# Scores in two orientations in the first four attention layers, transposed probabilities in the last

**Profile.** How to read it: one execution, slowest core, us unless ns; L and a number is a source line. 1 busy time by engine, 2 the same in 40 slices (tenths; PEclk the granted TensorE clock), 3 DMA queues, 4 the chain that set the end, 5 groups by cost and what they waited for, 6 DMA issues and landing times.

```text
span 486.9 us, 10644 instructions
## 1 busy us (share of the span) xinstructions
PE 441.7 (91%) x3650; PEld 302.1 (62%) x3650; DVE 343.4 (71%) x962; ACT 308.9 (63%) x839; POOL 77.9 (16%) x86
## 2 busy tenths in 40 slices
PE   1869899998999898998999989999899999999995
PEld 0446566764776576666766666676566666656663
DVE  0265877778988976579665898888766677567671
ACT  1223777758786868687777766775557645556651
POOL 0105500003700270101801009110001100000000
PEclk9997999999999999999999999999999999999999
DMA  8900000000000000000000000000000000000000
GB/s 280 380 1 2 1 2 2 1 2 1 1 2 1 3 2 1 1 1 2 1 2 1 1 1 2 1 2 2 1 1 1 2 2 0 1 1 3 1 12 11
DMA packets 2292, 8.97 MB, mean 18 GB/s; under 512 B 320, under 2 KB 1472, under 8 KB 1984
## 3 DMA queue, kind: packets, MB, share of 16 engines
q1 hardware_dynamic: 2240, 8.30, 4.6%
HBM read 8.04 MB, written 0.26 MB: 17 GB/s over the span
## 4 chain that ended last, share of the span: by engine, by line
PE 68%; DVE 11%; issue 9%; ACT 8%; DMA 1%; POOL 1%; SPq 0%; DVEq 0%; ACTq 0%
PE ps_t L507 16%; PE ps_o L527 13%; PE ps_s L499 9%; PE ps_s L488 7%; DVE neg_max L650 4%; PE ps_o L534 3%; ACT probs L815 3%; PE ps_g L560 2%; PE ps_p L603 2%; ACT probs_t L824 2%; PE ps_p L613 2%; PE ps_g L564 2%; PE ps_g L572 1%; PE ps_g L553 1%; PE ps_g L580 1%
## 5 line engine op out<-in xcount | busy, mean ns | idle before, releaser
L507 PEld LDWEIGHTS ps_t<-w_sb,probs 128*128 128x128 f32 x912 | 107.8, 141 | 62.2 <-ACT probs L815 28.5
L507 PE MATMUL ps_t<-w_sb,probs 128*128 128x128 f32 x912 | 140.6, 276 | 4.5 <-ACT probs_t L824 2.8
L815 ACT ACTIVATE probs<-biased,neg_max 128x256 f32<-128x256 f32 (+1 forms) x128 | 78.6, 614 | 79.6 <-DVE neg_max L662 79.2
L815 ACT ACTIVATE probs<-ps_s,neg_max 128x512 f32<-128x512 f32 x132 | 90.9, 689 | 59.6 <-DVE neg_max L650 58.2
L650 DVE TENSOR_REDUCE neg_max<-ps_s 128x1 f32<-128x512 f32 x132 | 89.1, 684 | 34.5 <-PE ps_s L499 34.3
L670 DVE COPY probs_t<-ps_t 128x512 f32<-128x512 f32 (+1 forms) x130 | 80.3, 618 | 0.6 <-issue 0.4
L917 POOL TENSOR_SCALAR q_split_heads<-q_all,col_sb 128x256 fp32r<-128x256 f32 x56 | 51.0, 932 | 148.1 <-DVE q_split_heads L741 148.1
L527 PE MATMUL ps_o<-probs_t,vals 128*8 128x128 f32 (+2 forms) x1312 | 67.2, 276 | 2.4 <-DVE attn_high L690 0.8
L824 ACT COPY probs_t<-ps_t 128x512 f32<-128x512 f32 (+1 forms) x130 | 67.3, 518 | 2.8 <-PE ps_t L507 2.8
L662 DVE CUSTOM_DVE_ANT_0 biased<-ps_s,neg_mask 128x512 f32<-128x512 f32 x64 | 43.8, 686 | 31.1 <-PE ps_s L488 31.1
L527 PEld LDWEIGHTS ps_o<-probs_t,vals 128*8 128x8 f32 (+2 forms) x1312 | 50.6, 111 | 15.8 <-issue 14.6
(11 more groups left out here) (118 smaller groups left out, 556.0 us busy)
## 6 DMA issues: line engine op xcount, KB each, us to landing
w_sb<-rest_w SPq DMA_DIRECT2D x1, 4096.0 KB, 18.0
vals<-early_w SPq DMA_DIRECT2D x1, 1344.0 KB, 8.8
ctx_sb<-ctx_t SPq DMA_DIRECT2D x1, 512.0 KB, 4.4
bv_sb<-bv_row SPq DMA_DIRECT2D x1, 512.0 KB, 18.5
w_sb<-first_w SPq DMA_DIRECT2D x1, 384.0 KB, 3.1
x<-x_t SPq DMA_DIRECT2D x1, 256.0 KB, 3.3
vals<-dist SPq DMA_DIRECT2D x1, 256.0 KB, 9.8
attn<-mask SPq DMA_DIRECT2D x1, 256.0 KB, 10.1
```

What stands on the lines that cost most here:

```text
L507: mm = pe.transpose(ps_t[:, u.n % 2, c * P:(c + 1) * P], probs[:, u.n % 3, c * P:(c + 1) * P], w("ident"))
L815: act.activation(probs[:, u.n % 3, 0:s.keys], src, ACT.Exp, bias=neg_max[:, u.n % 8:u.n % 8 + 1], scale=-1.0 if s.bias else 1.0, accum_out ...
```

**Old kernel.**

| | us |
|---|---|
| median of 3 executions (lowest to highest) | 490.36 (489.5 to 492.2) |
| the profiled execution's own time | 489.04 |
| its span in the profile | 486.9 |
| first scores product of layer s starts at | 36.09 |
| scores products of layer x, first to last start | 120.9 to 228.5 |

**Task.**

```python
# 0: one head of 128
x = softmax(q0(x) @ k0(ctx).T) @ v0(ctx) + x
# s: 16 heads of 8, keys are x itself (256), ALiBi bias -slope_h * |i - j|
x = layernorm(x + softmax(q @ k.T / sqrt(8) + bias) @ v @ Wo + bo)
# x: 16 heads of 8, keys from ctx (512)
x = layernorm(x + softmax(q @ k.T / sqrt(8)) @ v @ Wo + bo)
x = layernorm(x + (silu(a) * b) @ w3 + b3)        # a, b = split(x @ w12 + b12)
# 2: 16 heads of 8, keys and values from layernorm(ctx), queries from layernorm(x)
x = x + softmax(q @ k.T / sqrt(8)) @ v @ Wo + bo
x = x + silu(x @ W1 + b1) @ W2 + b2
# 3: 16 heads of 64, masked, keys and values from ctx
x = layernorm(x + where(mask, -inf, q @ k.T / sqrt(128)) softmaxed @ v @ Wfc + bfc)
```

**Modification.** In layers 0, s, x and 2 the probabilities are not transposed any more. The scores are made twice. Once with queries on the partitions (a "row"), for the row maxima only. These are split in a high and a low fp32r part and transposed for each group of four heads. Then once more with keys on the partitions (an "item": two heads, two chunks of 128 keys), where a product with two rows of ones, the last into the bank, adds the negated maxima, and ScalarE takes the exponential of 128 x 1024 straight into the form that the products with the values need. The sums of the probabilities come from columns of ones beside the values. Layer s gets stacked queries and keys in fp32r too, and its bias in the items from a product with the identity in bf16. The heads' queries are cut by DMA into a zeroed tile, where GpSimd and VectorE multiplied by masks; the stacked keys of x and 2 go through DRAM. Layer 3 keeps its rows, exponentials and transposes, and its value products take 256 columns (both halves of the queries). The value biases are folded into the output biases. The schedule is rebuilt: every step names what it comes after, and is placed by that.

```diff
-RING = 7
-FIRST_HEADS = {"s": 8, "x": 2, "2": 2, "3": 2}
+RING = 5
+R_BANKS, T_SLOTS = 2, 2
+TURN_LAG, TURNED_RING, PROBS_RING = 2, 8, 3
...
+def at(step, tick):
+    step.tick = max([tick] + [s.tick + (0 if s.eng == step.eng == "PE" else 1) for s in step.after])
+    STEPS.append(step)
...
+def glue(slot, tick, last):
+    b, layer = slot.b, slot.layer
+    first = [last] + last_glue
...
+        if (_s.layer, _s.b, _g) in QREADY:
+            _cur = max(_cur, QREADY[_s.layer, _s.b, _g].tick + MOVE_TICKS)
...
-            sp.dma_start(bv_sb, bv_rows.partition_broadcast(P)).then_inc(loaded, 16)
...
+            def row(r):
+                g, s = r.group, r.group.slot
+                to = ps_r[:, r.n % R_BANKS, :]
+                if r.n >= R_BANKS:
+                    pe.wait_ge(row_free, r.n - R_BANKS + 1)
...
+                    pe.matmul(to[:, 0:s.keys], q_heads[:, s.b, 4 * g.g + r.head, q], k_stack[s.layer][:, g.g, k],
+                              start=True, stop=True).then_inc(row_full, 1)
+
+            def turned_maxima(item):
+                g = item.args[0]
+                pe.wait_ge(split_done, 2 * g.n + 2)
...
+                        mm = pe.transpose(to[:, j * SQ + qt * P:j * SQ + (qt + 1) * P], maxima[:, 2 * qt + j, :], w("ident"))
+
+            def turned_scores(item):
+                g, hp, cc = item.args
+                s = g.slot
+                banks = [ps_t[:, 2 * (item.m % T_SLOTS) + c, :] for c in range(2)]
+                pe.wait_ge(constants, 4)
+                if s.layer == "s":
+                    for c in range(2):
+                        pe.matmul(banks[c], ident_b[:, :], dist_b[:, c, :].unsqueeze(1).to_broadcast([P, 2, SQ]),
+                                  start=True, stop=False)
...
+                        pe.matmul(banks[c], k_stack[s.layer][:, g.g, key:key + P],
+                                  q_heads[:, s.b, heads:heads + 2, :].rearrange("p h q -> p (h q)"),
+                                  start=s.layer != "s", stop=False)
+                pe.wait_ge(turn_free, g.shift.m + 1)
+                for c in range(2):
+                    at = 0 if s.layer == "0" else 64 * c + 32 * hp
+                    shift = shifts[at:at + 2, g.n % 2, :]
...
+                    mm = pe.matmul(banks[c], sign[at:at + 2, :].bitcast(F32R), shift, start=False, stop=True, tile_position=(at, 0))
+                mm.then_inc(turn_full, 1)
...
+            def value_products(v):
...
+                    for c in range(2):
+                        for i in range(4):
...
+                            mm = pe.matmul(o[32 * i:32 * (i + 1), high * SQ:(high + 1) * SQ],
+                                           v_head(s.layer, s.b * s.chunks + chunk, high * 4 + i, low),
+                                           p[:, c, i % 2, :], start=(g.g == 0 and chunk == 0), stop=final,
+                                           tile_position=(0, 32 * i))
...
+            dve.memset(q_heads[:, :, :, :].bitcast(F32), 0.0).then_inc(zeroed, 1)
+            dve.wait_ge(loaded, 16 * N_FIRST)
+            dve.wait_ge(constants, 1)
...
+                    else:
+                        ins = act.activation(to.rearrange("p c j q -> p (c j q)"), flat, ACT.Exp)
```

More of the change, by code:

```diff
@@ L34 @@
 H = 16
+V_WIDE = 8 * 48
 HD = P // H
@@ L121 @@
[L121 to L149, removed]
@@ L171, in q_stacks @@
[L171 to L193, removed]
@@ L196 @@
[L196 to L242, removed]
@@ L245, in ctx_norm @@
[L245 to L259, removed]
@@ L262, in keys3_steps @@
-def keys3_steps(chunks):
-    return [step for c in chunks for half in range(B)
-            for step in (("PE", "keys3", c, half), ("ACT", "keys3_bias", c, half))]
-def values3_steps():
-    return [step for half in range(2) for c in range(NC // P)
-            for step in (("PE", "values3", c, half), ("DVE", "values3_bias", c, half))]
-def load(t):
-    pv = tick(t - PV_LAG)
-    products = {"centre": 1, "variance": 1, "fc": 8}
-    glue = sum(products.get(step[1], 4) for _, step, _ in GLUE_AT[t] if step[0] == "PE")
-    return glue + (1 if pv and pv.n in GROUP_OF_END else 0)
@@ L313, with __init__ @@
-LAST_X = max(u.n for u in UNITS if u.slot.layer == "x")
-def program(nc, first_w, rest_w, early_w, cols, bv_rows, bv3_row, x_t, ctx_t, dist, mask, out):
+        self.groups = []
+class Group:
+    def __init__(self, slot, g, n):
+        self.slot, self.g, self.n = slot, g, n
+        self.t_items = []
+class Row:
+    def __init__(self, group, hp, qt, j):
+        self.group, self.hp, self.qt, self.j = group, hp, qt, j
+        self.head = 2 * hp + j
+class Turned:
+    def __init__(self, kind, *args):
+        self.kind, self.args = kind, args
@@ new lines, with __init__ @@
+class Values:
+    def __init__(self, group, part, items):
+        self.group, self.part, self.items = group, part, items
+class Step:
+    def __init__(self, eng, name, *args, after=(), pv=None, turned=None, b=0):
+        self.eng, self.name, self.args, self.b = eng, name, args, b
+        self.after, self.pv, self.turned = list(after), pv, turned
+ROW_AT, TURN_AT, PV_AT, STEPS = {}, {}, {}, []
+MOVED = [0, 0]
+def at(step, tick):
+    step.tick = max([tick] + [s.tick + (0 if s.eng == step.eng == "PE" else 1) for s in step.after])
+    STEPS.append(step)
+    step.moved = list(MOVED)
+    return step
@@ new lines, with chain, norm @@
+SLOTS = [Slot(layer, b) for layer in "0sx23" for b in range(B)]
+SLOT = {(s.layer, s.b): s for s in SLOTS}
+GROUPS, ready = [], {("0", 0): 1, ("0", 1): 1}
+last_glue, last_o, last_pair = [], [], []
+QREADY, OFREE = {}, {}
+def chain(b, tick, first, steps):
+    out = list(first)
+    for s in steps:
+        s.b = b
+        s.after += out
+        out = [at(s, tick)]
+    return out
+def norm(b, tick, first, g, e, dst):
+    return chain(b, tick, first, [
+        Step("PE", "centre"), Step("ACT", "square"), Step("PE", "variance"), Step("ACT", "log"),
+        Step("ACT", "rstd"), Step("DVE", "scale", g, dst), Step("DVE", "shift", e, dst)])
@@ new lines, in q_stacks @@
+def q_stacks(b, tick, first, w, src, bias, layer):
+    before, splits, moves = list(first), [], []
+    for r in range(2):
+        pe = at(Step("PE", "q_stacks", w, src, r, after=before, b=b), tick)
+        scale = at(Step("DVE", "q_scale", bias, r, after=[pe], b=b), tick)
+        low = at(Step("ACT", "q_lo", r, after=[scale], b=b), tick)
+        split = at(Step("DVE", "q_split", r, after=[low], b=b), tick)
+        before = [scale]
+        splits.append(split)
+        moves.append(Step("SP", "q_move", r, layer, after=[split], b=b))
+        for g in (2 * r, 2 * r + 1):
+            QREADY[layer, b, g] = moves[r]
+    for move in moves:
+        at(move, tick)
+    MOVED[b] += 1
+    return [splits[1]]
@@ new lines, with __init__, last_layer @@
+VSREADY, KSREADY, FC0 = {}, {}, {}
+MOVE_TICKS = 4
+class Unit:
+    def __init__(self, n, row):
+        self.n, self.row, self.b, self.h, self.qt = n, row, row.group.slot.b, 4 * row.group.g + row.head, row.qt
+UNITS3, UNIT_AT, VALUES3, PROBS3 = [], {}, {}, []
+def last_layer(s, cur, last):
+    for p in range(PAIRS):
+        group = s.groups[p // 2]
+        ready_q = QREADY["3", s.b, p // 2]
+        i = s.b * PAIRS + p
+        cur = max(cur, ready_q.tick + 1)
+        if i >= 2:
+            cur = max(cur, VALUES3[i - 2][1].tick - TURN_LAG)
+        for qt in range(2):
+            for j in range(2):
+                row = Row(group, p % 2, qt, j)
+                ROW_AT[cur] = row
+                UNITS3.append(Unit(len(UNITS3), row))
+                row.unit = UNIT_AT[cur] = UNITS3[-1]
+                cur += 1
+            t = cur - 1 + TURN_LAG
+            while t in TURN_AT:
+                t += 1
+            item = TURN_AT[t] = Turned("probs3", UNITS3[-2])
+            item.tick, item.k = t, len(PROBS3)
+            PROBS3.append(item)
+        first_at = cur - 1
+        before = [VALUES3[i - 2][1]] if i >= 2 else []
+        rec = at(Step("DVE", "recips", i, after=before, b=s.b), max(first_at + 3, max(PV_AT) + 1))
+        val = at(Step("PE", "values3", i, after=[rec] + last, b=s.b), PROBS3[-1].tick + 2)
+        back = [VALUES3[i - 2][2]] if i >= 2 else []
+        turn = at(Step("ACT", "recip_turned", i, after=[val] + back, b=s.b), 0)
+        norm3 = at(Step("DVE", "normalise3", i, after=[turn], b=s.b), 0)
+        VALUES3[i] = (rec, val, norm3)
+        last = [norm3]
+        if p == PAIRS - 2:
+            FC0[s.b] = at(Step("PE", "fc", 0, after=[norm3] + last_glue, b=s.b), norm3.tick + 1)
+            last_glue[:] = [FC0[s.b]]
+    return cur, norm3
@@ new lines @@
+_cur = 1
+for _s in SLOTS:
+    _cur = max(_cur, ready[_s.layer, _s.b])
+    for _g in range(1 if _s.layer == "0" else SG):
+        _s.groups.append(Group(_s, _g, len(GROUPS)))
+        if _s.layer != "3":
+            GROUPS.append(_s.groups[-1])
+    if _s.layer == "3":
+        _cur, _e = last_layer(_s, _cur, last_o)
+        last_o = [_e]
```

(208 more changed lines are left out.)

1184 lines of the change are left out of this document (598 added, 586 removed).

**Predicted.** The prediction took TensorE to bound the kernel almost everywhere. From 490 us it took 31 us of TensorE's net work and 6 us at the start, added 16 us of new waits: 469, stated as 468 us, range 436 to 501.

**After the run.** The kernel now needs 4.8% more time.

The kernel became slower: 515.7 us (median of 4 runs, 509.9 to 519.3) against 489.9 us. The ratio is 1.048, 95% interval 1.038 to 1.058; it leaves out the one execution of 519.3 us, which was over 1.5% slower than the fastest, while the medians of all executions are 25.8 us apart. The profiled execution took 515.6 us, span 513.8.

What follows compares the result with a forecast made beforehand.

Steps and rivals of the forecast that it cites:

- 16 us for new waits: Between layers: a chain of projections, norms and query moves, hidden by shorter attention and crossing queues with long exponentials, costs 16 us.
- 31 us that TensorE was to save: TensorE over the whole kernel: about 131 us of work removed, 100 us added, so 31 us less net.
- added products: Layers s, x and 2: 352 fp32r score and maxima products of 512 columns at 0.25 us each, 88 us.
- 12 us counted for them and the output products: Value and output products on TensorE get wider or fewer, saving 12 us.
- removed and added terms: TensorE's work taken out, 131 us, and put in, 100 us: score and maxima products plus transposes of maxima.
- TensorE bounds the kernel almost everywhere, so its work decides: Kernel before: TensorE is busy 441.7 of 486.9 us, so its work and new waits decide the time.
- 85 us for 656 transposes: All layers but the last: 656 of 912 transposes go, at 0.13 us each, saving 85 us of TensorE.
- 6 us saved at the start: First product's 9.3 us wait for bv_rows goes; new memsets and a longer first layer give some back, 6 us saved.
- slower, 514 us: Each fp32r product keeps 0.34 us (32 us more) and seam waits are 30 us: near 514 us; chance of slower 0.19.

**Why the prediction was wrong.**

The forecast was 468 us (436 to 501); the kernel took 515.7 us against 489.9. Two terms of the sum failed: the 16 us for new waits, and the 31 us that TensorE was to save.

**The main cause of the outcome is a queue of DMAs, which the prediction did not see.** The changed kernel brings the stacked keys of layers x and 2 back from DRAM by 16 reads each, and cuts the queries of the heads by small DMAs, all issued by SyncE. A query move of layer s stood behind the 16 reads for layer x and landed after 28.9 us instead of 2.0; VectorE, and behind it TensorE, waited 23 us. With the reads for layer x issued after the query moves of layer s the kernel took 504.8 us; with the reads for layer 2 moved as well, after the query moves of layer x, 495.0 us. So 20.7 of the 25.8 us lost come from the order of DMAs. The prediction had named the query moves, but counted them as a part of a chain of short steps between layers (16 us of new waits in all), each at its own price. The step that failed is that price: here a transfer cost what stood ahead of it. By the Trainium skill, page "DMA: Bandwidth & Descriptors", section "Queues, rings and completion order", the DMAs that one engine issues share a ring on each of the 16 DMA engines, and each ring starts its descriptors in order; the move that took 28.9 us agrees. TensorE also worked at half clock for some 8 us after the wait, but that is no loss of the queue: with the reads moved, the start of layer s had 8 us at a clock of 0.50 too.

Without these waits the kernel is still 27 us above the forecast and 5 us above the kernel before. What makes it up is TensorE's sum and the start; how the 27 us divide between them was not measured.

**"TensorE's net is 31 us less" was wrong: it was busy 6.8 us more.** Part of this is the clock: if busy time is weighted by the granted clock in slices of 2 us (an estimate from the trace), it is 435.9 us at full clock against 438.7, 3 us less instead of 31. The added products were sized well: in layers x and 2 a pair of score products takes 0.56 us and a pair of maxima products 0.43 us from start to start (medians), together 0.25 for each product, as estimated. But:
- the transposes were sized too high, from one row: four of them took 0.46 us from their start to the next (median of 109 places in layers x and 2), not 0.52, so 656 are 75 us of TensorE's time and not 85;
- the value products cost the same: 32 records of 128 columns took 0.99 us from start to start, 16 records of 256 columns for the same work 1.00 us; most of the 12 us counted for them and the output products was not there;
- layer 0 and layer s got work that the removed and added terms left out. Until the first row of layer s TensorE was busy 36.6 us in the changed kernel against 19.1: for each of the two batches 1.9 us for sums of the probabilities by a product with ones and 1.9 us for scores in fp32 a second time, then 4.4 us for queries and keys of layer s projected four times over, and 7.5 us of projections of the context that stood later before;
- folding the value biases is 12 products of one column in layer s, 2.9 to 3.3 us, and the 7 us behind them ran at a clock of 0.52, an estimated 3 us more.

**"TensorE bounds the kernel almost everywhere, so its work decides" was not shown by the row that it rested on, a busy share of 91%, and is wrong for layers x and 2 of the kernel before.** With 256 of its 512 transposes there left out, the kernel before took 488.9 us against 490.8; with the maximum taken over half of the scores there (29.5 us less of VectorE's work), 479.0 us against 489.8. The loop scores, maximum, exponential, free bank, with VectorE in it, held these layers up. The biggest term of the sum, 85 us for 656 transposes, therefore counted time that their removal alone does not give back in those layers; what it gives together with the copies of their results, and in layer s, was not tried. By the Trainium skill, page "Perfetto Trace Analysis", section "Identifying the Most-Contended Engine", the busy share of matmuls is no good measure of how near TensorE is to its roofline; this case shows something next to it, that at 91% busy 256 transposes fewer were worth 0.3% of the time.

**In the kernel after, TensorE's work does decide, which made the exchange a bad one.** Without the products that add the maxima the changed kernel (with the key reads of layer x later) took 477.0 us instead of 504.8: 28 us for 160 products. The change took work from VectorE (343 to 269 us), whose maxima had held up layers x and 2, and from ScalarE (309 to 244 us), and left TensorE with almost as much work as before.

**"6 us saved at the start" was wrong.** The wait at the start fell from 9.3 to 7.2 us only (now for `col_sb`), and layer s began 14.8 us later. The context's projections in its way are not the main reason: with them moved behind the first rows layer s began 2.8 us earlier, and the kernel took 504.1 us instead of 504.8.

**The case for "slower, 514 us" came near the time for the wrong reason.** It wanted each fp32r product to cost 0.34 us, and waits of 30 us at the seams; the products took 0.25 on average, and the long wait stood inside layer s, behind the reads.

What is left without the DMA waits, 495.0 against 489.8 us, reads by stage from the spans of 492.5 and 486.9: the start 14.7 us longer, layer s 8.3 us shorter (76.5 against 84.8), layers x, 2 and 3 and the end together 365.2 against 366.0. Within those 365 us layers x and 2 are 15.5 us shorter up to the first scores of layer 3 (212.2 against 227.7), and the rest, which takes over the last items of layer 2, is 14.7 us longer. So in layers x and 2 the new way is no slower than the old one, and it is no clear gain. Which step of layer 0's longer path makes the start late is open.

**What to carry to other kernels.**

A busy share, even of 91%, doesn't say that an engine sets the pace: leave out some of its work and some of its neighbour's, and see which one moves the time, before counting a saving. When work goes from two less busy engines to the busiest one, price every added instruction in full and every removed one at nothing until shown. Bulk transfers that are needed late belong in the queue behind the small ones that are needed now; a transfer's price is its own time and that of what stands ahead of it.

**What the runs showed of the hardware.**

The granted clock can fall to half while TensorE shows as busy all the time. In the changed kernel 12 fp32 products of one column (24 records) stand in layer s; then the clock falls, though no wait of TensorE stands between. First the timeline's line, then TensorE and the other engines in stretches, with the clock as the third number from the end:

```profile
123.08 3.25 PE L785 MATMUL ps_g<-col_sb,w_sb 128*128 128x1 f32 x24
...
120.00:123.00 3.00, 2.60 (x15) 1.56 (x13) 2.39 (x8) 1.98 (x4) 0.00 (x0) 1.00 0.52 63
123.00:125.00 2.00, 2.00 (x20) 1.92 (x18) 0.80 (x5) 0.85 (x2) 0.00 (x0) 1.00 0.52 66
125.00:132.00 7.00, 7.00 (x27) 4.52 (x30) 1.94 (x9) 1.09 (x2) 0.00 (x0) 0.52 0.50 66
132.00:134.00 2.00, 2.00 (x24) 1.44 (x17) 0.72 (x4) 0.31 (x1) 0.00 (x0) 0.96 0.04 4
```

The same happened at these products in all four runs made from the changed kernel. That they are the cause was not tried.

A pause of TensorE much shorter than those at the DMA waits was followed by half clock in two of the five kernels that have it (the changed kernel and four runs made from it), and not in the other three. In layer x of the kernel with the key reads of layer x later it stood still for 1.43 us, and then:

```profile
192.00:193.40 1.40, 0.01 (x2) 0.00 (x0) 1.24 (x4) 1.37 (x3) 0.00 (x0) 1.00 0.06 12
193.40:198.00 4.60, 4.56 (x23) 2.34 (x24) 1.29 (x2) 0.53 (x2) 0.00 (x0) 0.57 0.00 0
```

The timeline of TensorE there, and below it the same place of the changed kernel, where the same pause of 1.43 us left the clock at 1.00 and the value products took 1.07 us instead of 1.43:

```profile
193.44 1.43 PE L754 MATMUL ps_o<-probs,v_x 128*32 128x256 f32 x16 [1.43 <-DVE y L921]
...
205.24 1.07 PE L754 MATMUL ps_o<-probs,v_x 128*32 128x256 f32 x16 [1.43 <-DVE y L921]
```

So the pause alone does not decide it. The slower clock made layer x 4.5 us longer from its first row to its last (81.6 against 77.1 us).

In the kernel before, with half of the transposes of layers x and 2 left out, the granted clock there fell from 1.00 to 0.97, while TensorE waited 9.4 us longer for exponentials: part of what is taken from TensorE can be given back by the clock.

Reads of 128 KB that write 8 partitions each ran at 58 GB/s together at a DMA share of 0.48; that is a third of the rate for each busy engine that the first loads had (335 GB/s at 0.90). Why was not tried.
